# Extra TensorE products in some twenty waits of a nine-layer tower

### Which function is being tuned?

```python
def _L3_ffn_ref(hidden_states, ln_gamma, ln_beta, router_w, w1, w2):
    ...
    x = _layernorm(hidden_states, ln_gamma, ln_beta)
    tokens = x.reshape(-1, D)
    logits = tokens @ router_w
    probs = jax.nn.softmax(logits, axis=-1)
    topw, topi = jax.lax.top_k(probs, TOP_K)
    topw = topw / jnp.sum(topw, axis=-1, keepdims=True)
    ...
    h = jnp.einsum('td,edf->etf', tokens, w1)
    h = jax.nn.silu(h)
    y = jnp.einsum('etf,efd->etd', h, w2)
    out = jnp.einsum('te,etd->td', gates, y)
    return residual + out.reshape(Bz, Sz, D)

h = _L0_tok_ref(x, ...)                          # patches, two transformer layers
h = h + _L0_attn_ref(_layernorm(h, axis=-1), ...) # gated convolutions
h = h + _L0_ffn_ref(_layernorm(h, axis=-1), ...)
h = h + _L1_attn_ref(_layernorm(h, axis=-1), ...) # nystrom attention
h = h + _L1_ffn_ref(_layernorm(h, axis=-1), ...)  # moe1: 8 experts, top 2
h = h + _L2_attn_ref(_layernorm(h, axis=-1), ...) # test-time training
h = h + _L2_ffn_ref(_layernorm(h, axis=-1), ...)  # switch: 16 experts, top 1
h = h + _L3_attn_ref(_layernorm(h, axis=-1), ...) # softmax attention
h = h + _L3_ffn_ref(_layernorm(h, axis=-1), ...)  # moe3: 8 experts, top 2
```

### What does the change do?

A new helper multiplies the identity with a constant tile of 256 columns, with one result written over another, into a bank that the next job will start anew or that no job uses at the time. TensorE issues a number of these products ahead of certain waits; nobody waits for them and nothing reads them. The numbers are constants, from 1 to 60. By default they stand ahead of the first turn of every norm: 5 in the norm that is a stage of its own, 3 in a norm at the end of another stage. Others stand between logits and counts, ahead of the turning of the gates, behind the last job of a route stage, ahead of the first turn and behind the last block of the expert stages, in the test-time training and in the softmax attention. In the latter, two waits ahead of the first transpose change places too.

```diff
+def idle_products(c, pe, bank, n):
+    for _ in range(n):
+        pe.matmul(bank[:, 0:256], c.ident[:, :], c.before.rearrange("p a b -> p (a b)"), start=True, stop=True)
...
 class Norm:
-    def __init__(self, c, mem, s, X, XN, XT, width, eps, gain=None, shift=None):
+    def __init__(self, c, mem, s, X, XN, XT, width, eps, gain=None, shift=None, idle=(3, 0)):
+        self.idle = idle
...
         lo, n = self.parts[p]
+        if p == 0:
+            idle_products(self.c, pe, jobs.bank(key), self.idle[min(q, 1)])
         pe.wait_ge(self.s["norm_rows"], 2 * q + 2)
...
-def norm_and_turn(c, X, XN, XT, width, eps, gain=None, shift=None, returned=None):
+def norm_and_turn(c, X, XN, XT, width, eps, gain=None, shift=None, returned=None, idle=(5, 0)):
...
                     elif key[0] == "count":                      # route_top2
+                        idle_products(c, pe, bank, 9)
                         pe.wait_ge(s["picked"], 1)
...
                     elif key[0] == "turn":
+                        if key[1] == 0:
+                            idle_products(c, pe, bank, 14)
                         pe.wait_ge(s["gates_ready"], 1)
...
                     last.then_inc(s["product_ready"], 1)
+                idle_products(c, pe, c.bank[0], idle)
...
+                idle_products(c, pe, c.bank[5], idle)            # experts_in_blocks
                 turn(0)
                 turn(1)
...
                 outputs(BLOCKS - 1)
+                pe.wait_ge(s["rows_turned"], len(GROUPS))
+                idle_products(c, pe, c.bank[7], idle_end)
...
-        route_top2(c, router, gate, slots, block_expert, eps, b2, load_experts_in_route)
-        experts_in_blocks(c, name, block_expert, 2, 8, func, b1, affine, load_next=load_next)
+        route_top2(c, router, gate, slots, block_expert, eps, b2, load_experts_in_route, idle=30 if b1 else 60)
+        experts_in_blocks(c, name, block_expert, 2, 8, func, b1, affine, load_next=load_next, idle=18 if b1 else 11,
+                          idle_end=8 if b1 else 0)
...
                     elif kind == "aT":                           # test_time_training
+                        if n == 0:
+                            idle_products(c, pe, bank, 4)
                         pe.wait_ge(s["hidden_ready"], B)
...
-        experts_in_blocks(c, "switch", block_expert, 1, SE, ACT.Relu, meanwhile=meanwhile)
+        experts_in_blocks(c, "switch", block_expert, 1, SE, ACT.Relu, meanwhile=meanwhile, idle=26, idle_end=8)
...
+                        if (g, k) == (0, 0):                     # switch_route
+                            idle_products(c, pe, bank, 10)
                         pe.wait_ge(s["normed"], 4 * (g + 1))
...
+                        idle_products(c, pe, bank, 7)
                         pe.wait_ge(s["chosen"], 1)
...
+                idle_products(c, pe, c.bank[7], 38)
...
                         b, hg = group(p)                         # attention_heads
+                        small.bank_free(pe, ("turn", p))
+                        if p == 0:
+                            idle_products(c, pe, small.bank(("turn", p)), 7)
                         pe.wait_ge(*big.taken(("s", 2 * p + 1)))
-                        small.bank_free(pe, ("turn", p))
...
-            norm = Norm(c, mem, s, c.XN, c.XN, c.XT, D, c.eps5, c.col("moe3_gamma"), c.col("moe3_beta"))
+            norm = Norm(c, mem, s, c.XN, c.XN, c.XT, D, c.eps5, c.col("moe3_gamma"), c.col("moe3_beta"), idle=(9, 0))
...
+    def norm(idle):
+        return lambda returned: norm_and_turn(c, c.H, c.XN, c.XT, D, c.eps5, returned=returned, idle=idle)
...
+    top2_ffn(c, "moe1", ..., norm((16, 1)), True, ...)
...
+    switch_ffn(c, norm((10, 1)))
```

More of the change, by code:

```diff
@@ L301, in norm_and_turn @@
             jobs = Jobs(c, s, Norm.turns(width))
-            norm = Norm(c, mem, s, X, XN, XT, width, eps, gain, shift)
+            norm = Norm(c, mem, s, X, XN, XT, width, eps, gain, shift, idle)
             if returned:
@@ L1708, in pick_first_best, with route_top2 @@
     step.then(nc.vector.tensor_tensor(onehot, eq, bc(c.pick_top[:, :]), ALU.is_equal))
-def route_top2(c, router, gate, slots, block_expert, eps, b2=None, load=None):
+def route_top2(c, router, gate, slots, block_expert, eps, b2=None, load=None, idle=0):
     nc = c.nc
@@ L1916, in load_experts, with experts_in_blocks @@
         sp.dma_start(W[:, 0:E, FF + FF // 2:WROW], by_expert(c.w[name + "_b1"])).then_inc(c.wres_in, 16)
-def experts_in_blocks(c, name, block_expert, K, E, func, b1=False, affine=None, meanwhile=None, load_next=()):
+def experts_in_blocks(c, name, block_expert, K, E, func, b1=False, affine=None, meanwhile=None, load_next=(), idle=0, idle_end=0):
     nc = c.nc
@@ L2810, in load_moe3 @@
         load_affine(sp)
-    def norm(returned):
-        norm_and_turn(c, c.H, c.XN, c.XT, D, c.eps5, returned=returned)
-    top2_ffn(c, "moe1", c.tile["moe1_gate"], ACT.Gelu, 1e-9, norm, True, c.tile["moe1_b2"],
+    def norm(idle):
+        return lambda returned: norm_and_turn(c, c.H, c.XN, c.XT, D, c.eps5, returned=returned, idle=idle)
+    top2_ffn(c, "moe1", c.tile["moe1_gate"], ACT.Gelu, 1e-9, norm((16, 1)), True, c.tile["moe1_b2"],
              load_experts_in_route=lambda sp: load_experts(c, sp, "moe1", 8, b1=True), load_next=TTT_LATE + LATE)
@@ L2818, in later_layers @@
     ttt_mem.close()
-    switch_ffn(c, norm)
+    switch_ffn(c, norm((10, 1)))
     softmax_attention(c, load_moe3)
```

### What does the profiler show before the change?

How to read it: one execution, slowest core, us unless ns; L and a number is a source line. 1 busy time by engine, 2 the same in 40 slices (tenths; PEclk the granted TensorE clock), 3 DMA queues, 4 the chain that set the end, 5 groups by cost and what they waited for, 6 DMA issues and landing times. The chain is left out here.

```text
span 1334.3 us, 20640 instructions
## 1 busy us (share of the span) xinstructions
PE 1044.2 (78%) x8039; PEld 820.9 (62%) x8039; DVE 553.8 (42%) x1352; ACT 382.2 (29%) x858; POOL 240.1 (18%) x257
## 2 busy tenths in 40 slices
PE   6898887998977749962999489619995898608994
PEld 6476485554645639952999354519993455508994
DVE  0574864352247675543122462431225154521223
ACT  0434534233223313220444230302222244402320
POOL 0100873331000000014222000021222000141221
PEclk9888898898976769965999699759996989658997
DMA  9400000000200000045854296034442900016443
GB/s 369 131 1 0 0 1 1 2 1 0 69 0 1 0 1 4 3 86 141 269 161 145 72 209 128 1 113 154 145 146 70 176 1 2 1 58 201 152 150 104
DMA packets 53408, 109.18 MB, mean 82 GB/s; under 512 B 6232, under 2 KB 34768, under 8 KB 53184
## 3 DMA queue, kind: packets, MB, share of 16 engines
q1 hardware_dynamic: 37232, 83.65, 22.7%
q0 software_dynamic: 5856, 13.20, 2.9%
q10 hardware_dynamic: 10224, 11.01, 2.6%
HBM read 89.51 MB, written 18.34 MB: 81 GB/s over the span
## 5 line engine op out<-in xcount | busy, mean ns | idle before, releaser
L2010 PE MATMUL psum<-moe_w,moe_hidden 128*128 128x192 f32 x552 | 99.4, 331 | 0.0
L251 PE MATMUL psum<-ident,normed 128*96 128x128 f32 (+1 forms) x168 | 36.1, 348 | 73.5 <-DVE normed L242 58.5
L2010 PEld LDWEIGHTS psum<-moe_w,moe_hidden 128*128 128x128 f32 x552 | 88.6, 190 | 2.9
L2086 DVE TENSOR_SCALAR moe_rows<-psum 128x192 f32<-128x192 f32 x46 | 16.5, 358 | 162.4 <-PE psum L2010 162.4
L1958 POOL DMA_INDIRECT returned_rows<-moe_rows,moe_goes_to x46 | 48.0, 1044 | 187.4 <-DVE moe_rows L2086 187.4
L251 PEld LDWEIGHTS psum<-ident,normed 128*96 128x96 f32 (+1 forms) x168 | 21.7, 159 | 86.0 <-DVE normed L242 45.1
L1995 PE MATMUL psum<-moe_rowsT,moe_w 128*128 128x128 f32 x552 | 72.7, 284 | 1.7 <-ACT moe_rowsT L2038 1.7
L1995 PEld LDWEIGHTS psum<-moe_rowsT,moe_w 128*128 128x128 f32 x552 | 70.7, 200 | 2.5 <-ACT moe_rowsT L2038 2.1
L2071 DVE COPY moe_w<-experts_w 128x1158 f32 (+1 forms) x46 | 35.0, 763 | 51.0 <-issue 28.4
L2057 ACT ACTIVATE moe_hidden<-psum,moe_w 128x128 f32<-128x128 f32 x138 | 38.2, 375 | 60.1 <-PE psum L2000 60.1
L1979 PE MATMUL psum<-ident,moe_rows 128*128 128x128 f32 x46 | 15.1, 328 | 48.7 <-DMA moe_rows<-block_rows 48.7
(11 more groups left out here) (479 smaller groups left out, 2350.0 us busy)
## 6 DMA issues: line engine op xcount, KB each, us to landing
moe_w<-moe_w_dram SPq DMA_DIRECT2D x46, 576.0 KB, 3.8
switch_w<-switch_w_dram SPq DMA_DIRECT2D x23, 576.0 KB, 3.7
block_rows<-zero_row SPq DMA_DIRECT2D x3, 2219.5 KB, 13.8
experts_w<-moe_w_dram SPq DMA_DIRECT2D x2, 2304.0 KB, 19.6
experts_w<-moe_w_dram SPq DMA_DIRECT2D x6, 768.0 KB, 23.4
experts_w<-switch_w_dram SPq DMA_DIRECT2D x1, 4608.0 KB, 37.3
experts_w<-switch_w_dram SPq DMA_DIRECT2D x3, 1536.0 KB, 39.1
patches<-patches_dram ACTq DMA_DIRECT2D x8, 512.0 KB, 11.5
```

The source lines that it names most:

```text
L251: last = pe.transpose(jobs.bank(key)[0:n, i * P:(i + 1) * P], self.XN[:, 2 * q + i, lo:lo + n], self.c.ident[:, :])
L2010: last = pe.matmul(c.bank[2 * u][:, 0:D], hid[b % 2][:, m, :], r2[b % RING2][:, m, :], start=(m == 0), stop=(m == FT - 1))
L2086: nc.vector.tensor_scalar(xs[:, b, 1:1 + D], c.bank[2 * (b % RING)][:, 0:D], 1.0, None, ALU.mult).then_inc(s["outputs_taken"], 1)
```

### How long did it take before?

| what | value |
| --- | --- |
| time, median of 3 runs | 1331.42 us (1327.24 to 1334.22) |
| the profiled execution, its span | 1336.02 us, 1334.3 us |
| mean granted clock of TensorE | 0.843 |
| TensorE busy (matmul) | 1044.2 us, 78%, 8039 instructions |
| VectorE, ScalarE, GpSimd busy | 553.8, 382.2, 240.1 us |

### What did the forecast say?

Busy time times missing clock in the touched stages bounded the gain at about 75 us. Counted gains of 46 us less 10 us cost gave 36 us off 1331.4, so 1295 us, with 1272 to 1322 holding it 8 times in 10.

### Did it help?

New time over old: 0.9964, so close to no change.

With the change the kernel takes 1327.49 us, the median of 14 runs, against 1332.95 us of 14 runs before: a ratio of 0.9964, 95% interval 0.9948 to 0.998. That is 5.5 us faster; 36 us had been forecast. The profiled execution has a span of 1326.5 us (1334.3 before).

A forecast was written before the change was run, and what follows sets the result against it.

The forecast's parts named there:

- 46 us of gain: All touched stages: sum of the gains counted on from work after the products running at a higher clock.
- 10 us of cost: Norms without a first wait, and products starting at half speed that overrun waits or hold up the engines' meeting: 10 us.
- the forecast's sentence on the other side: Clock falls in gaps between a norm's later turns; products overrun waits by 1 us in most of twenty places: about 1343 us.
- logits: Logits of three routers: 3.5 us gained each, half of the 6.97 us that moe1's 32 products take.
- gate turns and bias: Gate turns and bias products of moe1: 3.5 us gained.
- first blocks of the expert stages: Starts of three expert stages, where blocks begin at the lower clock: 3.3 us gained each.
- training, projections and heads: Starts of the test-time training, the attention's projections and the heads: 10 us gained together.
- norms and all the rest: Norms and what follows them, in the tokenizer and later: about 12 us gained.
- The price per product: Each added product of 256 columns: about 0.44 us at full clock, scaled from 331 ns for 192 columns; 0.9 at half.
- into waits: The added products were taken to stand in TensorE's waits, such as 58.5 us for normed and 48.7 for gathered rows.
- Three products at a norm without a wait: Norms ending another stage often have no wait at their first turn, so three products cost 1.3 us there.

### Why was the prediction wrong?

The forecast was 1295 us, 36 us less than before; measured were 5.5 us less (1332.95 to 1327.49 us, ratio 0.9964, interval 0.9948 to 0.998). The clock did rise, from a mean of 0.843 to 0.914, and work on the path ran faster where it held. The step that failed: it was taken that products ahead of a wait bring the work behind that wait to the full clock, 46 us of gain for 10 us of cost. The clock fell again between these products and the work (shown best by moe1's logits, 6.96 us as before), and at the starts of two expert stages the products ran past the wait and the blocks began 9.6 us later in all, which used up nearly all of the 10. Both stood in the forecast's sentence on the other side, the gaps without a price in its sum. By the runs the gaps weigh more: products in them took 9.3 us off the changed kernel, fewer products at the expert starts 5.6, both together 16.

By the times at which the same instructions start in the two profiled executions, the terms of the sum came to: logits 3.3 us of 10.5, gate turns and bias 0.2 of 3.5, first blocks of the expert stages 5.3 of 10, training, projections and heads 5.1 of 10, norms and all the rest 3 of 12. That is 16.9 us, less 9.2 net for the blocks that began later: 7.7, about what the spans of the two profiled executions differ by (1334.3 and 1326.5 us).

**The first cause: ahead of the expert blocks the products run past the wait.** For the starts of three expert stages 10 us of gain were counted. From the last scatter to the first output copy the three stages (moe1, switch, moe3) took 17.9, 22.8 and 23.2 us before, and 21.1, 25.2 and 21.4 us with the change, 3.8 us more in all. The clock gave what was forecast in kind: from the blocks' first product to the first output copy 8.8, 10.5 and 10.5 us became 7.7, 7.7 and 9.2, a gain of 5.3. But the first products of moe1 and switch began 4.3 and 5.3 us later behind the scatter (moe3 0.5 sooner), since TensorE was still at 18 and 26 products when the rows were there and ScalarE free to copy them; in switch ScalarE stood waiting for TensorE for 4.8 us. With 4, 5 and 7 products there the blocks began within 0.6 us of where they had before, and the kernel took 1321.9 us; with no products around the expert starts it took 1320.3 us, 7 us less than with the change. The price per product came out right (0.44 us forecast, 8.01 / 18 = 0.445 measured), in part by luck: the 331 ns that it was scaled from are the mean length of one record, and a product has two that overlap; the busy time of those products, 99.4 us over 276, would have given 0.48. What failed here was to take "into waits" as given: moe1's 48 products behind the routing are 21 us at that price, and the wait there was 15.3 us; the switch's 64 are 28 us, the wait 21.4. Only moe3's 71, 31.6 us, went into their 32.0, and there the first block did not begin later.

**The second cause, and by the runs the larger: the clock fell in the gaps between a norm's turns.** Three routers' logits were to gain 3.5 us each. In moe1 and moe3 they took 6.97 us before and 6.96 after, since the clock was down when they began: the products stood ahead of a norm's first turn, and in moe1 TensorE did 0.6 us of work in each of the later turns, with up to 1.54 us of idling ahead of one. The clock was at 0.99 up to 584 us and at 0.50 from there to 592. Only in switch, where ten products stand ahead of the turns next to the logits, did they go from 6.98 to 3.71 us (4.5 to 5.2 in the other kernels with the same ten products). With products in the later gaps too the kernel took 1318.2 us, 9.3 us less, and the logits 4.22 and 5.04 us. So the mechanism of the forecast was right, and its reach was not: in moe1 the products ended 5.3 us ahead of the logits, and the clock that they had won was gone when these began.

The Trainium skill's page "TensorE: Matmul & The Clock Gate", section "HAM oscillation — how this bites in real kernels", says that a kernel whose bursts of products are separated by waits for transfers pays the transition again at each wait. The traces here show the like with shorter pauses, of at most 1.54 us between moe1's turns: 0.50 over its logits.

**The two causes together are most of the gain that could be had.** With fewer products at the expert starts (4, 5 and 7) and products in the norms' gaps the kernel took 1311.5 us, 16 us less than the changed kernel, about the sum of the two alone, and 21.7 us less than before (ratio 0.9845, 0.9811 to 0.9878). With the gaps filled and no products at the expert starts it took 1317.8 us. So products that fit are worth some 6 us at the starts, 4.5 of it read as faster first blocks; 10 had been counted. They are worth that only with the gaps filled: without it, fitting counts did no better than none (1321.9 and 1320.3 us). And to take away all products at the starts was worth 7 us in the changed kernel and nothing with the gaps filled (1318.2 and 1317.8 us); in the traces 3 us of that lie at moe3, where the products had fitted and where the logits happened to take 1.7 us more, and the rest stays open.

**Gate turns and bias products of moe1, 3.5 us: not on the path.** They did get faster, but GpSimd scatters at the same time: before, its first scatter starts at 605.72 us and its last at 624.96, and the last bias is added at 615.57. VectorE's first bias sum came 3.8 us earlier, the scatter 2.4, of which 2.2 were there when the logits began. No run had these products alone; this is read from the traces.

**Training, projections and heads, 10 us: half of it.** In the profiled execution the projections gained 1.5 us and the heads 4.5 (their start had 0.50 before and 1.00 after; that two waits there change places was not tried alone). The training lost 0.9, in the last turn of the norm ahead of it, and its own products gained nothing. Training and projections began at the lower clock (0.52 in the stretch where the training starts), which is the second cause again. With the gaps filled they began at 1.00; the projections then gained 3.4 us, while the training won 2.5 at its start and lost 3.1 further on, where the clock fell again.

**Norms and what follows them, 12 us: mis-sized.** Up to moe1's logits the lead was 2.2 us (the first feed-forward stage alone won 2.7), and later norms gave about as much back: 0.85 us each ahead of the training and of the projections, where one product at the lower clock, 1.06 us, stands ahead of the last turn (with none there, or at the full clock, the loss is gone), and 1.4 us by which the returned rows of switch landed later behind their issue, in this execution alone. The clock still fell at other norms of the tokenizer (0.57 from 48 to 56 us).

**Three products at a norm without a wait, 1.3 us each: did not cost that.** The first turn came later (by 1.3 us in the tokenizer's first feed-forward norm), but the norm's later turns wait for VectorE and caught up; at the last turns no delay was left. The work of other engines did not lengthen either: VectorE was busy 553.8 us before and 553.6 after.

What stays open is the rest, 16.5 us from the best run to the forecast. Part of it was off the path from the start, as shown for the bias; how much each norm of the tokenizer could still give was not tried.

### What carries over to other kernels?

Products that keep TensorE's clock up belong into a wait only up to the event that ends it: take the event's time from the trace of the changed kernel, since work ahead of the wait gets faster too and the wait moves, and leave them out where the count can't be fitted (26 of them began the switch blocks 5.3 us later, for 2.9 us that the full clock gave back). The last release need not be the one that the wait is named after: in switch the rows were in SBUF 6.0 us before ScalarE, still issuing loads, could copy them. Look at every gap between them and the work that shall profit, not at the longest wait alone, and ask whether that work is on the path at all. Judge by the time from the wait's release to the next engine's first result, not by the mean clock: it rose by 8% here while the time fell by 0.4%, and with no products at the expert starts it was lower (0.886) and the kernel faster.

### What did the runs show of the hardware?

- The logit products of moe1 and moe3 filled 7 us without a gap, and the clock stood at 0.50 in the stretches around them, before and after. Being busy by the record did not bring it up within these 7 us.
- In the expert stages ScalarE issues five loads ahead of its first copy, and where the turned rows were there the copy began within 0.1 us behind the last issue (899.53 and 899.58 us in switch before). In switch and moe3 the fifth issue alone lasted from 4.1 to 6.9 us, most of the four ahead of it 0.4 to 0.6 each; so in no run did the blocks there begin before the issues ended, 9.7 to 12.2 us behind the scatter, and that end moves by over 2 us between the profiled executions.
- The clock changes at moments that the program does not set. The changed kernel and the two variants that differ from it only at the expert starts began moe1's logits at 584.24, 581.96 and 582.08 us, with the same instructions ahead. A few microseconds in one place of one execution prove nothing by themselves; what is said above of whole kernels rests on the timed runs.
- The meeting of the engines follows TensorE too: in moe1 the products behind the route stage ended after the last scatter, and the loads of the gathered rows were issued 4.07 us behind that scatter's start, for 3.31 before.
